# Norm and routing steps spread over a block, two segments in turn, a later selection, and an earlier softmax mask

**Profile.** How to read it: one execution, slowest core, us unless ns; L and a number is a source line. 1 busy time by engine, 2 the same in 40 slices (tenths; PEclk the granted TensorE clock), 3 DMA queues, 4 the chain that set the end, 5 groups by cost and what they waited for, 6 DMA issues and landing times.

```text
span 1786.9 us, 42724 instructions
## 1 busy us (share of the span) xinstructions
PE 1675.2 (94%) x17190; PEld 1468.4 (82%) x17190; DVE 1204.0 (67%) x3508; ACT 890.8 (50%) x1955; POOL 503.9 (28%) x438
## 2 busy tenths in 40 slices
PE   7799999999999999999999999999999999987998
PEld 6698888889888888888888888888888888875555
DVE  6665857675775757675776858576766757577554
ACT  6464646365653646365654646454655635442131
POOL 2332323232332323232322323232322323120251
PEclk9899999999999999999999999999999999988999
DMA  6102121202102120202112021212012020224957
GB/s 191 27 20 72 34 71 31 80 31 56 44 29 74 35 66 31 80 31 59 40 39 72 27 72 33 72 31 74 25 47 64 27 72 27 82 83 147 306 121 212
DMA packets 121780, 122.06 MB, mean 68 GB/s; under 512 B 24032, under 2 KB 101296, under 8 KB 121456
## 3 DMA queue, kind: packets, MB, share of 16 engines
q1 hardware_dynamic: 118224, 113.52, 21.2%
q0 software_dynamic: 3328, 5.81, 1.6%
q10 hardware_dynamic: 32, 0.01, 0.0%
HBM read 94.90 MB, written 24.40 MB: 67 GB/s over the span
## 4 chain that ended last, share of the span: by engine, by line
PE 80%; DVE 15%; issue 4%; ACT 1%; DMA 0%; DVEq 0%; ACTq 0%
PE bank_p L1449 22%; PE bank_v L1567 13%; PE chain_k L1500 5%; PE chain_q L1500 5%; PE chain_k L1522 4%; PE bank_s L1470 4%; PE chain L1500 3%; PE bank_a L1457 3%; PE bank_v L1457 3%; PE bank_v L1549 2%; PE bank_a L1549 2%; PE bank_p L1480 2%; PE bank_p L1624 1%; PE bank_a L1538 1%; DVE rows_place L944 1%
## 5 line engine op out<-in xcount | busy, mean ns | idle before, releaser
L588 POOL TENSOR_TENSOR step_place<-step_place 128x512 f32<-128x512 f32 x128 | 165.0, 1289 | 581.4 <-ACT step_place L734 429.0
L756 ACT ACTIVATE step_place<-chain_q,step_place 128x128 f32<-128x128 f32 x384 | 113.0, 367 | 336.0 <-DVE step_place L988 336.0
L1567 PE MATMUL bank_v<-step_place 128*128 128x256 f32 x1024 | 228.2, 384 | 0.7 <-ACT step_place L767 0.7
L1449 PE MATMUL bank_p<-xt_hi,w_hi 128*128 128x256 f32 x1024 | 220.4, 297 | 2.9 <-DVE w_lo L909 2.3
L1567 PEld LDWEIGHTS bank_v<-step_place 128*128 128x128 f32 x1024 | 195.3, 192 | 30.1 <-issue 2.6
L1449 PE MATMUL bank_p<-xt_hi,w_lo 128*128 128x256 f32 x1024 | 206.6, 283 | 0.0
L1449 PE MATMUL bank_p<-xt_lo,w_hi 128*128 128x256 f32 x1024 | 206.6, 283 | 0.0
L1449 PEld LDWEIGHTS bank_p<-xt_hi,w_hi 128*128 128x128 f32 x1024 | 158.9, 192 | 22.4 <-issue 14.2
L595 POOL TENSOR_TENSOR step_place<-step_place 128x512 f32<-128x512 f32 x128 | 160.7, 1275 | 0.0
L1449 PEld LDWEIGHTS bank_p<-xt_hi,w_lo 128*128 128x128 f32 x1024 | 160.0, 192 | 0.0
L1449 PEld LDWEIGHTS bank_p<-xt_lo,w_hi 128*128 128x128 f32 x1024 | 159.9, 192 | 0.0
(11 more groups left out here) (219 smaller groups left out, 4080.5 us busy)
## 6 DMA issues: line engine op xcount, KB each, us to landing
step_place<-in_L_attn_Wo_dram SPq DMA_DIRECT2D x128, 256.0 KB, 2.7
step_place<-beta_all SPq DMA_DIRECT2D x64, 256.0 KB, 3.3
expert_place<-in_L_ffn_w_dram SPq DMA_DIRECT2D x24, 512.0 KB, 8.2
expert_sums<-zero SPq DMA_DIRECT2D x16, 272.0 KB, 5.0
expert_rows<-rows_place SPq DMA_DIRECT2D x15, 288.0 KB, 2.3
step_place<-in_L_attn_x_dram SPq DMA_DIRECT2D x16, 256.0 KB, 2.8
turned<-in_L_attn_x_dram SPq DMA_DIRECT2D x16, 256.0 KB, 3.7
x_rows<-rows_place SPq DMA_DIRECT2D x16, 256.0 KB, 2.8
```

The lines of the kernel that those rows point to most:

```text
L588: nc.gpsimd.tensor_tensor(dl[seg][:, :, 0:DK], val[:, seg, :, :], beta_rows[:, :, :], ALU.mult).then_inc(s["vb_ready"], 1)
L756: ins = nc.scalar.activation(to[:, j, :], t[:, at:at + DK], ACT.Copy, scale=rd[:, seg, r:r + 1])
L1449: ins = mm(out, w[:, g, m, c, col], x[:, c, :, :].rearrange("p s t -> p (s t)"), start=i == 0, stop=i == len(parts) - 1)
L1567: ins = mm(bank_v[:, b * D:(b + 1) * D], att[:, b * PIECES + i, :], wo[:, i % WR, :], start=(i == 0 and b == 0), stop=(i == PIECES - 1), s ...
```

**Old kernel.**

- time, median of 3 runs: 1784.16 us (1783.76 to 1785.04)
- the profiled execution: 1788.71 us, span 1786.9 us
- mean granted clock of TensorE: 0.982 of full speed
- busy: PE (matmul), PEld (weight load): 1675.2 us (94%), 1468.4 us (82%)
- busy: DVE (VectorE), ACT (ScalarE), POOL (GpSimd): 1204.0 (67%), 890.8 (50%), 503.9 us (28%)
- chain that ended last: PE 80%, DVE 15%, issue 4%, ACT 1%

**Computes.**

```python
def step(carry, seg):                      # 32 segments of 64 tokens, 16 heads
    mem, z = carry
    qq, kk, vv = seg
    sigma_q = elu(qq) + 1.0
    scores = where(causal_mask, qq @ kk.T / scale, -inf)
    att_dot = softmax(scores) @ vv
    att_mem = sigma_q @ mem / (sigma_q @ z)
    sigma_k = elu(kk) + 1.0
    delta = vv - sigma_k @ mem / (sigma_k @ z)
    mem_new = mem + sigma_k.T @ delta
    z_new = z + sigma_k.sum(rows)
    att = beta * att_mem + (1.0 - beta) * att_dot
    return (mem_new, z_new), att @ Wo
x = x + attention(layernorm(x))
h = layernorm(x)
# gate: sigmoid(h @ gate_w.T); the best 2 of 4 groups of 8 experts (by the sum of their two best),
# then the best 4 experts in them, weighted; a capacity of 64 slots for each of 32 experts
x = x + sum_of_picked_experts(h) + shared_expert(h)
```

**Change tried.** Inside the blocks, the second and third Newton round of the norm, its scaling and several gate steps move to other places of VectorE's program. `gate_best` is cut in two (`gate_top` is its second half). Mask and row maxima of the softmax go ahead of `delta(n, 0)`. The split of the first weights is spread, on ScalarE and VectorE. `attend` alternates the two segments, and signals once for both. In the last block 7 of the 16 selection steps move behind the blocks (8 steps there instead of 1).

```diff
@@ -590,7 +590,7 @@
         def values_attended(n, seg):
             if n:
-                pool.wait_ge(s["av_mm"], 2 * (n - 1) + seg + 1)
+                pool.wait_ge(s["av_mm"], n)
             pool.wait_ge(s["vb_ready"], 2 * n + seg + 1)
             nc.gpsimd.tensor_tensor(vo[:, seg, :, :], val[:, seg, :, :], dl[seg][:, :, 0:DK],
                                     ALU.subtract).then_inc(s["vo_ready"], 1)
@@ -799,6 +799,8 @@
                 act.wait_ge(s["s_shifted"], n + 1)
                 nc.scalar.activation(sm[:, :, :], sm[:, :, :], ACT.Exp, scale=KSCALE
                                      ).then_inc(s["s_exp"], 1)
+                if first and g + 2 < NG:
+                    split_hi(g + 2, 0)
                 if not nxt:
                     shared_silu(0, 0)
                 if n:
@@ -806,6 +808,9 @@
                 if nxt:
                     for h in range(2):
                         queries(n + 1, h)
+                if first and g + 2 < NG:
+                    split_hi(g + 2, 1)
+                    split_hi(g + 2, 2)
                 if g == 1 and not first:
                     side_x1t(blk)
                 if g == 2 and not last:
@@ -818,9 +823,6 @@
                                      bank_s[:, :], ACT.Copy).then_inc(s["pt_ready"], 1)
                 if nxt:
                     values(n + 1, 1)
-                if first and g + 2 < NG:
-                    for i in range(3):
-                        split_hi(g + 2, i)
                 if g == 1 and not first:
                     logits_exp(blk)
                 if g == 2 and not last:
@@ -1016,8 +1018,8 @@
             ins.then_inc(s["mem_ready"], 1)
         def attended(n):
+            dve.wait_ge(s["av_mm"], n + 1)
             for seg in range(2):
-                dve.wait_ge(s["av_mm"], 2 * n + seg + 1)
                 dve.wait_ge(s["am_ready"], 2 * n + seg + 1)
                 t = (am[0][:, n % 2] if seg == 0 else am[1][:, 0]).rearrange("p j d -> p (j d)")
                 nc.vector.tensor_tensor(t, t, seg_bank[seg][:, :], ALU.add
@@ -1083,6 +1085,10 @@
                                  scb[:, :, :].rearrange("p b (g e) -> p b g e", g=GR),
                                  gm[:, :, :].unsqueeze(3).to_broadcast([128, B, GR, GE]), ALU.mult))
             link(v.tensor_scalar_add(tmpx[:, :, 0:E], tmpa[:, :, :], 0.0), True)
+        def gate_top(blk):
+            link, v = gate_link(blk, 11), nc.vector
             for b in range(B):
                 ins = v.max(ttop[:, b, :], tmpx[:, b, 0:E])
             link(ins)
@@ -1206,7 +1212,6 @@
                 if n:
                     attended(n - 1)
-                delta(n, 0)
                 dve.wait_ge(s["s_mm"], n + 1)
                 if n:
                     dve.wait_ge(s["pt_mm"], n)
@@ -1217,8 +1222,23 @@
                 dve.wait_ge(s["s_masked"], n + 1)
                 nc.vector.tensor_reduce(smx[:, :], sm[:, :, :], axis=AX.X, op=ALU.max
                                         ).then_inc(s["s_max"], 1)
+                delta(n, 0)
+                if g == 1 and not first:
+                    x1_newton(blk, 1, 1)
+                if g == 3 and not first:
+                    gate_best(blk)
                 if nxt:
                     sigma_k(n + 1, 0)
+                if g == 1 and not first:
+                    x1_newton(blk, 2, 1)
+                if g == 2 and not first:
+                    gate_scores(blk)
+                if g == 3 and not first:
+                    gate_top(blk)
+                if last:
+                    earliest((1, 1, 0, 0)[g])
                 state_last(n, g, 0)
                 if nxt:
                     sigma_k(n + 1, 1)
@@ -1230,39 +1250,42 @@
                 dve.wait_ge(s["s_inv"], 2 * n + 1)
                 nc.vector.reciprocal(sinv[:, :], ssum[:, :]).then_inc(s["s_inv"], 1)
+                if first and g + 2 < NG:
+                    split_lo(g + 2, 0)
                 if g == 0 and not last:
                     x_stats(blk + 2)
+                if g == 1 and not first:
+                    x1_apply(blk)
                 if g == 2 and not first:
-                    gate_scores(blk)
+                    gate_group_sums(blk)
                 if g == 3 and not first:
                     gate_picks(blk)
                 if last:
-                    earliest((0, 1, 2, 2)[g])
+                    earliest((1, 0, 0, 0)[g])
                 delta(n, 1, nxt)
                 if nxt:
                     for h in range(2):
                         sigma_q(n + 1, h)
                 if first and g + 2 < NG:
-                    for i in range(3):
-                        split_lo(g + 2, i)
+                    split_lo(g + 2, 1)
+                    split_lo(g + 2, 2)
                 if g == 0 and not first:
                     residual(blk)
                     x1_stats(blk)
-                    x1_newton(blk, 0, NEWTONS)
-                    x1_apply(blk)
+                    x1_newton(blk, 0, 1)
                 if g == 1 and not last:
                     x_newton(blk + 2, 0, NEWTONS)
                     x_apply()
                 if g == 2 and not first:
-                    gate_group_sums(blk)
                     gate_groups(blk)
-                    gate_best(blk)
                 if g == 3 and not first:
                     gate_weights(blk)
                     picks(blk)
                 if last:
-                    earliest((1, 3, 3, 3)[g])
+                    earliest((0, 2, 2, 1)[g])
                 if g == 2 and not last:
                     xt_lo_part(blk + 2)
                 if nxt:
@@ -1271,7 +1294,7 @@
         blocks(dve, body)
         attended(NT - 1)
-        earliest(1)
+        earliest(ROUNDS)
         dve.wait_ge(s["list_step"], 2 * ROUNDS)
         for q in range(4):
             ins = nc.vector.tensor_copy(mid[:, q * CAP:(q + 1) * CAP],
@@ -1291,6 +1314,7 @@
         gate_group_sums(NBLK)
         gate_groups(NBLK)
         gate_best(NBLK)
+        gate_top(NBLK)
         gate_picks(NBLK)
         gate_weights(NBLK)
         picks(NBLK)
@@ -1528,17 +1552,17 @@
             pe.wait_ge(s["pt_ready"], n + 1)
             if not more:
                 pe.wait_ge(s["att_ready"], 2 * n)
-            for seg in range(2):
-                pe.wait_ge(s["vo_ready"], 2 * n + seg + 1)
-                if more:
-                    pe.wait_ge(s["v_ready"], 2 * (n + 1) + seg + 1)
-                for j in range(HG):
+            pe.wait_ge(s["vo_ready"], 2 * n + 2)
+            if more:
+                pe.wait_ge(s["v_ready"], 2 * (n + 1) + 2)
+            for j in range(HG):
+                for seg in range(2):
                     for b in range(B):
                         half = b if seg == 0 else 1 - b
                         ins = mm(seg_bank[seg][ROWS[half], j * DK:(j + 1) * DK],
                                  pt[ROWS[b], j, seg, :], vo[ROWS[b], seg, j, :],
                                  start=True, stop=True)
-                ins.then_inc(s["av_mm"], 1)
+            ins.then_inc(s["av_mm"], 1)
         def attended_transposes(n):
             for seg in range(2):
```

**Forecast.** TensorE was taken to bound the 64 steps, apart from its wait for VectorE's last state update. The sum was 1784 - 70 (waits) - 30 (matmuls) + 10 (costs) - 8 (clock) = 1686 us, 8 times in 10 between 1658 and 1722 us.

**After the run.** Change in run time: -6.4%.

The changed kernel takes 1669.24 us (median of 4 runs, 1668.89 to 1669.50), the kernel before 1783.96 us beside it: a ratio of 0.9357, 95% interval 0.934 to 0.9373, so 114.7 us less. The profiled executions have spans of 1667.5 us after and 1786.9 us before, 119.4 us apart.

A forecast was written before the change was run, and what follows sets the result against it.

The forecast's parts named there:

- 70 us of waits: At the next step's scores on TensorE: about 70 of 79.4 us waiting for VectorE's last state update come back.
- 30 us of matmuls: In `attend`: alternating segments cut eight rounds of four from 1.6 to about 1.1 us, 64 times 0.5 us.
- 8 us of clock: On TensorE: less idle time may hold its clock better, called a few us and entered as 8 us off.
- 10 us of costs: Added time: 5 us for selection behind the last step, 5 us for new waits where moved steps run against GpSimd.
- wait of about 2.3 us in a typical block: At the scores: the wait in a typical block, less than the at least 3 of 6.4 us leaving VectorE's stretch.
- 5 us for the later selection: Behind the last step: about 8 moved selection steps cost an estimated 5 us, part hidden by the output projection.
- 5 us for moved steps that run against GpSimd: Where moved VectorE steps run against GpSimd: small new waits, some 5 us in all.
- The mask and the maxima ahead: Ahead of the first differences on VectorE: masking and maxima go into time waiting for numerators; no separate size given.
- The strongest way to a slower time: Norm scaling and group sums stretch under GpSimd, holding updates 2 us in three steps of four; segments gain nothing: about 1810 us.

**Why the prediction was right in its cause and short in its size.**

The prediction was 1686 us, between 1658 and 1722 us, and the kernel took 1669.2 us, against 1784 us before. Its sum was 70 us of waits, 30 us of matmuls and 8 us of clock off, and 10 us of costs on top, 98 us in all; 114.7 us came. The causes were right; the clock was sized too small, and the costs too large.

**The main cause.** The gain comes from taking gate and norm work on VectorE out of the end of the steps, so that the state update that the next step's scores need comes in time. TensorE's wait there fell from 79.4 us in 32 times to 6.8 us in 3. Putting only the norm's steps back gave 2.29 us of wait in each of the 14 middle blocks again (3.42 us in one) and 1715.5 us in place of 1669.2 us; putting only the gate's steps back gave 2.64 us a block (3.78 us in one) and 1722.0 us. The prediction had said about 70 of the 79.4 us; 72.6 us came. Its wait of about 2.3 us in a typical block was read a little high: the two waits were 1.81 and 2.15 us.

**The segments in turn.** `attend`, which multiplies probabilities and values at a step's end, now alternates the two segments. The prediction priced that at 64 times 0.5 us, some 30 us, from the place in the trace where matmuls of both segments already ran side by side. The size is right in the changed kernel: with the segments one after the other again it took 1699.2 us, 30.0 us more, and a step's `attend` went from 1.03 to 1.52 us. The prediction added this to the waits and did not say that it hangs on them. Alone, in the kernel before, the same edit gave 0.13%: in half the steps VectorE set the time at which the scores started, so the wait grew from 79.4 to 93.7 us, and the clock took most of the rest. The Trainium skill, "TensorEngine Tiling (Array Packing)", section "64×64 Mode (4 tiles)", lists the four quarters of the array as separate tiles; the trace agrees, with a pair in each bank every 0.11 us.

**The clock.** The prediction gave it 8 us, in one vague clause, and this is the term that it sized worst. Taken in steps of 2 us over each profile, TensorE's busy time times the share of the clock that was not granted adds up to 25.8 us before and 6.7 us after: 19 us, and not 8 us. Of these, 9 us lie in the 14 middle blocks: in the kernel before most of them took 98.65 us, but in five the clock fell to 1.2 GHz behind a wait, and they took 100.2 to 102.4 us; after the change all 14 take 92.6 to 92.7 us. Over the whole span the mean granted clock rose from 0.982 to 0.993.

**The costs.** The prediction set 5 us for the later selection and 5 us for moved steps that run against GpSimd. Both were too large. The norm's scaling does take 1.41 us in its new place, beside GpSimd's work, where the same form for the block's input takes 0.74 us. But at the step's end it had taken 2.4 to 2.6 us, also beside GpSimd, and in its new place no matmul waits for it within the blocks. With the selection back in the last block the kernel took 1670.7 us, so where it stands makes no measurable difference: behind the last block TensorE waits 8.7 us for the norm with the later selection and 1.7 us without, but the last block is 3.8 us shorter with it, and what follows 3.1 us longer. All of TensorE's idle time but the wait for the state update grew by 5.2 us together.

**The mask and the maxima ahead.** The prediction said that they go into time in which VectorE waits for numerators. They do, but they were not in the way where they stood: with them behind the differences the kernel took 1671.5 us, no measurable difference from 1669.2 us, and 13 of the 14 middle blocks took 92.6 to 92.7 us, as in the changed kernel.

**The strongest way to a slower time**, state updates held for 2 us in three steps of four by the moved steps, did not come: in the 14 middle blocks TensorE no longer waits for a state update at all.

The sum, then, over the profiled executions, whose spans are 119.4 us apart: 72.6 us of waits, 31.4 us of matmuls (64 x 0.49) and 19.1 us of clock off, and 5.2 us of other idle time on top, make 117.9 us; the other 1.5 us are open. In the first block, TensorE's waits for the state update fell from 11.8 to 6.0 us. Which edit did that was not tested; the spread split of the first weights is among them.

**What to carry to other kernels.**

Look for the instruction that a bottleneck engine waits for at a step's end, and ask what stands ahead of it on its own engine and is not needed yet; here work of 3 to 4 us, moved into gaps that the timeline already showed, was worth over 40 us at each of two places. Shorter matmuls ahead of such a wait can give next to nothing until the wait is gone (some 2 us here, and 30 us behind it), so two changes of this kind are tried together before one is thrown away. A wait of TensorE can cost more than its length, here about 1.6 us more where the clock fell behind it, so price it with the clock of the stretch behind it.

**What the runs showed of the hardware.**

The clock fell to 1.2 GHz after some waits of TensorE, and did not after others of the same length in the same execution: behind one wait of 2.15 us 69 matmul records ran in 3.5 us, behind another 50. In the 14 middle blocks of the kernel before it fell after three of 13 waits of 2.15 us, and after none of 13 waits of 1.81 us. With only the gate's steps put back in the changed kernel, which gives one wait of 2.64 us a block, it fell after four of 13 of them. With nothing but the segments in turn in the kernel before, a block has a wait of 2.64 us and a second one of 2.29 us, and the clock fell after all 13 waits of 2.64 us. So length alone does not say whether it falls. What does was not settled here.

On matrices of 64 x 64, the order of the program decided how many matmuls ran at once. With all matmuls of one bank first, two records started about every 0.11 us, and the two banks overlapped only around the change from one to the other; in turn, four started in that time throughout, for 1.03 us in place of 1.52 us.
